# Cross-attention and quantised feed-forward: the opening's work shared out anew, and the second chunk's keys and queries prepared behind the first row maxima

## Chip, cores and metric

One core of one Trainium2 chip. The metric is the device time of one execution in microseconds (us), the median over repeated runs.

## What is computed

Two residual layers over x (64 sequences of 64 tokens, 128 features, so 4,096 tokens) with a context of the same shape:

```python
x = x + xattn(layernorm(x), ctx, ctx)          # 16 heads of 8
x = x + ffn(layernorm(x))                      # 128 -> 512 -> 128, quantised

def xattn(query, key, value, ...):
    q, k, v = proj(query, Wq, bq), proj(key, Wk, bk), proj(value, Wv, bv)
    q = q * cos + rotate_half(q) * sin         # rope, also for k
    k = k * cos + rotate_half(k) * sin
    attn_w = softmax(einsum('bhqd,bhkd->bhqk', q, k) * 8 ** -0.5)
    return (attn_w @ v) @ Wo.T + bo

def ffn(x, ...):                               # both linears quantise input and weight per tensor
    return qlinear(gelu(qlinear(x, w1, b1)), w2, b2)
```

The layer norms have no weights. All matrix products of the attention are float32.

## The kernel before

The tokens are cut into 8 chunks of 512 (8 sequences, four tiles of 128). The attention runs in 16 half-chunk iterations i = 0..15; chunk c is used in iterations 2c and 2c+1. The order of every engine's work is written out by hand, and all engines meet only through semaphores.

**One chunk's preparation.** DVE takes the moments of x (`moments`: four `bn_stats`, four `bn_aggr`), POOL turns them into 1/std and a shift (`moments_of`), and the tiles are normalised into `xn`: by DVE for chunk 0 (`normalise_first`, L870), by ACT for the others (`normalise`, L606). PE transposes `xn` (`turn_x`, L305), ACT copies the result to `xT` (`take_x`, L595), PE projects queries from `xT` or keys from the context (`project`, L297). Rope: DVE shuffles the projection (L849) and multiplies by the cosine (L851), ACT adds the bias to the shuffled one (`bias_turned`, L599), POOL multiplies it by the sine (`by_sine`, L757), and the sum is `rows` (DVE's `first_rows`, L860, for chunk 0; POOL's `rope`, L767, else). `rows` is then spread into four masked copies, one per lane: for chunk 0 by multiplications (DVE L864 and ACT L631, two copies of the keys each; ACT two of the queries, DMAs the other two), for later chunks by four DMAs of the SP queue (`place`, L258). Values: PE's `values` (L316) and ACT's `place_v` (L621) into one of three buffers `v_blk`, which DVE's `zero_v` cleared (a memset of 1,152 columns and two of 64).

**One iteration.** PE `score(i)` (L336) writes scores into banks 0 to 3; DVE `row_max(i)` takes the maxima (two `TENSOR_REDUCE`, L877) and splits them in two bf16 parts (L882, L884); PE `turned_score(i, 0)` and `(i, 1)` (L349) write the transposed scores over the same banks, `turn_max(i)` (L362) turns the maxima, ACT copies them to `mT` (L661), PE `shift(i)` (L370) subtracts them, ACT takes two exponentials (L665), and the next `score` waits for both. `weigh`, `turn_att` and `combine` of iteration i-1 lie in between, and so does the preparation of a chunk to come: in iteration 0, the projection of the second chunk's queries and its values stand behind `shift(0)`.

**The opening before.** PE: `project(K,0,5)`, `turn_x(0)`, `project(Q,0,0)`, `project(K,1,5)`, `values(0)`, six warming products, `score(0)`, the product that makes the attention's bias (bank 7), six warming products, `turn_x(1)`, then the rest of iteration 0. ACT: `take_x(0)`, both `bias_turned`, two constants, `mask(K,2)`, `mask(K,3)`, `mask(Q,0)`, `mask(Q,1)`, `normalise(1)`, `place_v(0)`, `bias_turned(K,1)`, `take_x(1)`, then the loop. Bank 4 takes `turn_x(1)` and then `values(1)`; bank 5 takes projections and `turn_max`.

The shared instruction of the iteration's hand-over, ahead of the functions:

```python
                wait(pe, exp_done, 2 * i)      # score(i): both exponentials of i-1 are through
```

## Time and profile before

| | us |
|---|---|
| median of 3 runs | 186.97 (186.57 to 187.93) |
| profiled execution, device time | 186.54 |
| its span in the trace | 184.8 |
| PE busy | 161.3 (87%) |
| DVE busy | 162.0 (88%) |
| ACT busy | 125.9 (68%) |
| POOL busy | 98.1 (53%) |

The span is the stretch of the trace from the first to the last instruction; 1.7 us of the profiled execution lie outside it. Engines: PE is the matrix engine (PEld its weight loads), DVE the vector engine, ACT the scalar engine, POOL is GpSimd, SP issues the DMAs. Busy shares are averages over stages that differ: here only the first 45 us are of interest, and in them it counts which wait ends last at each hand-over.

### The profile page before, as it was taken

The page shows a single profiled execution, that of the slowest core. Times are in us where ns is not written, and L with a number is a line of the kernel's source. Part 1 is how long each engine was busy: PE and PEld are TensorE (multiplying, and loading weights), DVE is VectorE, ACT ScalarE, POOL GpSimd, SP SyncE. Part 2 cuts the span into 40 slices and gives each one's busy share as a digit, 9 for nine tenths or more (in the row PEclk, how much of TensorE's full clock was granted, in tenths as well). Part 3 has the DMA queues.
Part 4 walks back from the last instruction along what each step waited for, and adds up shares of the span by engine and source line. Part 5 has one row for each costly group of instructions (what it writes and reads, how often), then busy time and mean ns, then how long its engine had stood idle before and what let it go on. Part 6 is the DMA issues. An engine that isn't in the chain of part 4 may idle for free.

```text
span 184.8 us, 8301 instructions
## 1 busy us (share of the span) xinstructions
PE 161.3 (87%) x3507; PEld 110.9 (60%) x3507; DVE 162.0 (88%) x417; ACT 125.9 (68%) x192; POOL 98.1 (53%) x158
## 2 busy tenths in 40 slices
PE   7687999998998999999899999999978785566993
PEld 2244676785866767678576777777746421112792
DVE  5899895989889898898987889999997869997994
ACT  8468778295676848748668574773635699992980
POOL 3272796675856865876686376532305269000900
PEclk9999999999999999999999999999999999997599
DMA  5702233222231212312131101010000000000047
GB/s 188 253 0 82 74 108 82 95 63 67 67 106 46 76 60 63 114 46 75 60 132 60 47 19 60 5 64 4 4 0 5 0 0 0 4 0 0 28 161 268
DMA packets 6997, 11.95 MB, mean 65 GB/s; under 512 B 1392, under 2 KB 1904, under 8 KB 6960
## 3 DMA queue, kind: packets, MB, share of 16 engines
q1 hardware_dynamic: 6960, 11.42, 18.4%
q8 instruction: 28, 0.46, 1.0%
q14 instruction: 9, 0.07, 0.1%
HBM read 5.51 MB, written 2.10 MB: 41 GB/s over the span
## 4 chain that ended last, share of the span: by engine, by line
PE 47%; DVE 35%; issue 8%; ACT 6%; DMA 1%; POOL 1%; DVEq 0%; ACTq 0%
DVE hmax L1104 9%; DVE nmx L877 9%; PE banks L349 8%; PE banks L336 7%; PE banks L384 6%; PE banks L297 5%; PE banks L582 4%; PE banks L316 3%; PE banks L396 3%; PE banks L402 3%; ACT hidden L665 2%; PE banks L370 2%; DVE stats L834 2%; DMA res<-in_x 1%; PE banks L555 1%
## 5 line engine op out<-in xcount | busy, mean ns | idle before, releaser
L877 DVE TENSOR_REDUCE nmx<-banks 128x16 f32<-128x1024 f32 x32 | 37.7, 1218 | 6.2 <-PE banks L336 6.2
L665 ACT ACTIVATE hidden<-banks 128x1024 f32<-128x1024 f32 x32 | 31.0, 1021 | 10.9 <-PE banks L370 10.9
L384 PEld LDWEIGHTS banks<-v_blk,hidden 128*64 128x64 f32 x960 | 29.2, 138 | 5.8 <-issue 5.8
L384 PE MATMUL banks<-v_blk,hidden 128*64 128x18 f32 x960 | 30.7, 212 | 0.0
L349 PE MATMUL banks<-hidden,rows_k 32*64 32x128 f32 x1024 | 22.7, 280 | 3.5 <-DVE nmx L877 2.3
L349 PEld LDWEIGHTS banks<-hidden,rows_k 32*64 32x64 f32 x1024 | 15.3, 131 | 7.5 <-issue 5.8
L336 PE MATMUL banks<-hidden,rows_q 32*64 32x256 f32 x512 | 18.0, 386 | 1.9 <-DVE rows_q L860 1.2
L1104 DVE TENSOR_REDUCE hmax<-hidden 128x1 f32<-128x1024 f32 (+1 forms) x17 | 18.4, 1148 | 1.0 <-ACT hidden L697 1.0
L661 ACT ACTIVATE mT<-banks 128x128 bf16<-128x128 f32 x16 | 4.4, 277 | 20.1 <-PE banks L362 20.1
L697 ACT ACTIVATE hidden<-banks,b1s,s 128x1024 f32<-128x1024 f32 (+1 forms) x17 | 18.0, 1188 | 0.2
L757 POOL TENSOR_TENSOR by_sink<-turnedk,early_sb 128x512 f32<-128x512 f32 x8 | 10.2, 1275 | 10.6 <-ACT turnedk L599 10.6
L757 POOL TENSOR_TENSOR by_sinq<-turnedq,early_sb 128x512 f32<-128x512 f32 x8 | 10.4, 1303 | 8.1 <-ACT turnedq L599 8.1
L430 PE MATMUL banks<-zeros 128*128 128x512 bf16 x43 | 13.1, 439 | 1.4 <-POOL lift L730 1.0
L546 PE MATMUL banks<-xqT,w1q 128*128 128x512 bf16 x32 | 9.0, 377 | 5.9 <-ACT hidden L697 4.5
L772 POOL TENSOR_SCALAR var<-mv 128x2 f32<-128x2 f32 x16 | 3.6, 224 | 19.9 <-DVE mv L915 16.4
L751 POOL TENSOR_TENSOR res<-res,att_bias 128x512 f32<-128x512 f32 x8 | 10.2, 1272 | 6.9 <-DVE nmx_parts L884 6.9
L336 PEld LDWEIGHTS banks<-hidden,rows_q 32*64 32x64 f32 x512 | 10.2, 131 | 5.1 <-issue 3.8
L612 ACT ACTIVATE xn<-res,shift,rstd 128x128 f32<-128x128 f32 x30 | 13.0, 482 | 0.3 <-POOL shift L782 0.2
L402 PEld LDWEIGHTS banks<-mid_sb,attT 128*128 128x128 f32 x60 | 8.6, 190 | 7.4 <-DVE attT L900 7.4
L774 POOL TENSOR_TENSOR rstd<-var,neg_half 128x2 f32<-128x2 f32 x16 | 11.5, 719 | 1.3
L606 ACT ACTIVATE xn<-res,shift,rstd 128x128 f32<-128x128 f32 x28 | 12.0, 484 | 0.2
L820 POOL TENSOR_SCALAR hidden<-hidden,inv_h 128x512 f32<-128x512 f32 x4 | 4.7, 1180 | 13.8 <-DVE inv_h L1116 13.8
(151 smaller groups left out, 351.3 us busy)
## 6 DMA issues: line engine op xcount, KB each, us to landing
res<-in_x SPq DMA_DIRECT2D x8, 256.0 KB, 3.0
hidden<-in_ctxT SPq DMA_DIRECT2D x8, 256.0 KB, 3.7
hidden<-rows_q SPq DMA_DIRECT2D x30, 64.0 KB, 2.1
hidden<-rows_k SPq DMA_DIRECT2D x28, 64.0 KB, 1.9
out<-res SPq DMA_DIRECT2D x6, 256.0 KB, 2.3
late_sb<-in_late SPq DMA_DIRECT2D x1, 578.0 KB, 3.6
out<-res SPq DMA_DIRECT2D x4, 128.0 KB, 1.9
mid_sb<-in_mid SPq DMA_DIRECT2D x1, 385.0 KB, 5.6
```

Source lines behind the costliest of these rows:

```text
L336: mm = nc.tensor.matmul(bank[g][e * SEQ:(e + 1) * SEQ, t * 256:(t + 1) * 256].rearrange("p (l k) -> p l k", l=LANES), rows[Q][u][rows_of(g ...
L349: nc.tensor.matmul(bank[g].rearrange("p (s x q) -> p s x q", s=2, q=SEQ)[h * SEQ:(h + 1) * SEQ, :, 2 * t + e, :], rows[K][u][rows_of(g), t ...
L384: mm = nc.tensor.matmul(bank[6][e * SEQ:(e + 1) * SEQ, (t * PAIRS + j) * VC:(t * PAIRS + j + 1) * VC], probs[i % 2][:, j // 2, j % 2, t, e ...
L402: mm = nc.tensor.matmul(bank[7][:, (1 + t) * P:(2 + t) * P], attT[i % 2][:, t, :], w_o, start=True, stop=True, skip_group_check=True)
L430: nc.tensor.matmul(bank[b].rearrange("p (x n) -> p x n", x=4), zeros[:, :], zeros[:, :].unsqueeze(1).broadcast_to((P, 4, P)), start=True, ...
L606: nc.scalar.activation(xn[c % 2][:, t, :], res[:, g, :], ACT.Identity, bias=shift1[:, g:g + 1], scale=rstd1[:, g:g + 1]).then_inc(xn_ready, 1)
L612: nc.scalar.activation(xn2[:, t, :], res[:, t, :], ACT.Identity, bias=shift2[:, t:t + 1], scale=rstd2[:, t:t + 1]).then_inc(xn2_ready, 1)
L665: nc.scalar.activation(probs[i % 2][:, g:g + 2, :, :, :, :].rearrange("p g s t e q -> p (g s t e q)"), scores[:, g:g + 2, :].rearrange("p ...
L697: nc.scalar.activation(hidden[:, m, first:first + count, :].rearrange("p c n -> p (c n)"), banks[:, UP_BANK[k]:UP_BANK[k] + count, :].rear ...
L757: nc.gpsimd.tensor_tensor(by_sin[n][:, :].rearrange("p (b s) -> p b s", s=SEQ), turned[n][:, :].rearrange("p (b s) -> p b s", s=SEQ), sin_ ...
L877: nc.vector.tensor_reduce(nmx[i % 2][:, g:g + 2, :].rearrange("p g x -> p (g x)"), scores[:, g:g + 2, :].rearrange("p g (x k) -> p (g x) k ...
L1104: nc.vector.tensor_reduce(hmax[:, k:k + 1], hidden[:, m, first:first + count, :].rearrange("p c n -> p (c n)"), X, ALU.max, apply_absolute ...
```

## The change

Chunk 0: DVE normalises only tiles 0 and 1; POOL does tiles 2 and 3 (new semaphore `xn_pool`). POOL, not DVE, clears `v_blk` 1 (first thing) and 2 (behind its two tiles). The masked copies of the first keys: one on DVE, two on ACT (lanes 1 and 2), lane 3 on POOL behind both sine products. DVE's moments of chunk 1 move from between the two ropes to behind `rows_q`, the product for the attention's bias goes ahead of `score(0)` (bank 5), and DVE adds it up before the first maxima.

Chunk 1: `project(K,1)` goes behind `values(0)` and into bank 7. DVE's rope of it comes behind the first maxima and the moments of chunk 2; ACT's `bias_turned(K,1)` comes behind both exponentials of iteration 0. PE's `turn_x(1)` comes behind `shift(0)`, and ACT's `take_x(1)` between the two exponentials of iteration 0. `place_v(0)` goes ahead of `normalise(1)`. POOL's `moments_of(2)` comes ahead of its loop, and `add_bias(0)` in iteration 1.

Core of the diff (semaphore thresholds that only follow from these are left out):

```diff
@@ PE @@
             project(Q, 0, 0)
-            project(K, 1, 5)
             values(0, 6, 0)
             values(0, 6, 1)
-            warm(WARM[1], 7)
+            project(K, 1, 7)
+            warm(WARM[1], 4)
+            pe.wait_ge(bvbc_ready, 1)
+            pe.wait_ge(roped_cos[K], 1)
+            nc.tensor.matmul(bank[5][:, 0:P], bv_bc[:, :], w_o, start=True, stop=True).then_inc(bias_psum, 1)
             for i in range(NH):
...
                 else:
-                    pe.wait_ge(bvbc_ready, 1)
-                    nc.tensor.matmul(bank[7][:, 0:P], bv_bc[:, :], w_o, start=True, stop=True).then_inc(bias_psum, 1)
                     warm(WARM[2], 4)
-                    turn_x(1, 4, 0)
-                    turn_x(1, 4, 1)
...
                 if i:
                     turn_att(i - 1)
+                else:
+                    turn_x(1, 4, 0)
+                    turn_x(1, 4, 1)
                 if c < NCH:
                     project(K if k_turn(i) else Q, c, 5)
@@ ACT @@
+            mask(K, 1)
             mask(K, 2)
-            mask(K, 3)
             mask(Q, 0)
             mask(Q, 1)
+            place_v(0, 6)
             normalise(1, range(TPC))
-            place_v(0, 6)
-            bias_turned(K, 1)
-            take_x(1, 4)
...
                                          scale=SCALE).then_inc(exp_done, 1)
+                    if i == 0 and g == 0:
+                        take_x(1, 4)
+                if i == 0:
+                    bias_turned(K, 1)
@@ POOL @@
+            zero_v(1)
             moments_of(0)
+            normalise_first()
+            zero_v(2)
             pool.wait_ge(early_loaded, 16)
             by_sine(K, 0)
             by_sine(Q, 0)
+            mask(K, 3)
             moments_of(1)
+            moments_of(2)
             for i in range(NH):
...
-                if i == 0:
-                    moments_of(2)
+                if i == 1:
+                    add_bias(0)
@@ DVE @@
             zero_v(0)
             moments(0, 4)
-            zero_v(1)
             normalise_first()
             dve.wait_ge(early_loaded, 16)
             rope(K, 0, 5)
-            moments(4, 4)
             rope(Q, 0, 0)
             first_rows(K)
             mask(K, 0)
-            mask(K, 1)
-            first_rows(Q)
-            rope(K, 1, 5)
             dve.wait_ge(mid_loaded, 16)
             nc.vector.tensor_scalar(bv_bc[:, :], id_sb, 0.0, bv_sb, ALU.mult, ALU.add).then_inc(bvbc_ready, 1)
+            first_rows(Q)
+            moments(4, 4)
+            dve.wait_ge(bias_psum, 1)
+            nc.vector.tensor_tensor(att_bias[:, :], bank[5][:, 0:P], bo_bc, ALU.add).then_inc(att_bias_ready, 1)
             dve.wait_ge(parts_zeroed, 2)
             for i in range(NH):
...
                 row_max(i)
                 if i == 0:
-                    dve.wait_ge(bias_psum, 1)
-                    nc.vector.tensor_tensor(att_bias[:, :], bank[7][:, 0:P], bo_bc, ALU.add).then_inc(att_bias_ready, 1)
                     moments(8, 4)
-                    zero_v(2)
+                    rope(K, 1, 7)
```

## Rows read from the trace of the kernel before

**Rows 1.** Waits, 0 to 24 us: who waited for whom, total, times, longest.

```profile
PE banks L336 <- DVE rows_q L860: 1.2, 1, 1.2
```

**Rows 2.** Timeline of DVE (start us, length us, instruction, count, idle before).

```profile
6.33 1.12 DVE L870 TENSOR_SCALAR xn<-res,mv,rstd 128x128 f32<-128x128 f32 x4
8.65 0.87 DVE L834 BATCH_NORM_STATS2 stats<-res 128x6 f32<-128x128 f32 x4
9.87 0.73 DVE L849 STREAM_SHUFFLE turnedq<-banks 128x512 f32<-128x512 f32 x1
13.56 0.68 DVE L860 TENSOR_TENSOR rows_q<-by_cosq,by_sinq 128x512 f32<-128x512 f32 x1
15.44 0.28 DVE L986 TENSOR_SCALAR bv_bc<-early_sb,mid_sb 128x128 f32<-128x128 f32 x1
15.63 2.35 DVE L877 TENSOR_REDUCE nmx<-banks 128x16 f32<-128x1024 f32 x2
18.24 0.19 DVE L884 TENSOR_TENSOR nmx_parts<-nmx,nmx_parts 128x32 bf16<-128x32 f32 x1
```

**Rows 3.** Timeline of POOL, same columns.

```profile
5.04 1.04 POOL L741 TENSOR_TENSOR rstd<-var,neg_half 128x4 f32<-128x4 f32 x1
11.43 1.52 POOL L757 TENSOR_TENSOR by_sinq<-turnedq,early_sb 128x512 f32<-128x512 f32 x1 [0.77 <-ACT turnedq L599]
14.96 0.20 POOL L745 TENSOR_TENSOR shift<-neg_mean,rstd 128x4 f32<-128x4 f32 x1
```

**Rows 4.** POOL's memset by shape: count, busy us, mean ns, idle before.

```profile
L734 POOL MEMSET hidden<- 128x1024 f32 x1 | 1.0, 952 | 0.0
```

**Rows 5.** Two lines alone: ns min/median/max, first to last start us, forms.

```profile
L864 DVE TENSOR_SCALAR hidden<-rows_k,early_sb x2: 473/890/1306, 11.9 to 13.2; 128x512 f32<-128x512 f32 x2
...
L820 POOL TENSOR_SCALAR hidden<-hidden,inv_h x4: 690/1183/1666, 171.1 to 174.2; 128x512 f32<-128x512 f32 x4
```

**Rows 6.** Timeline of ACT.

```profile
8.05 0.60 ACT L595 ACTIVATE xT<-banks 128x512 f32<-128x512 f32 x1 [2.32 <-PE banks L305]
15.57 1.63 ACT L606 ACTIVATE xn<-res,shift,rstd 128x128 f32<-128x128 f32 x4
19.16 0.60 ACT L595 ACTIVATE xT<-banks 128x512 f32<-128x512 f32 x1
19.65 0.27 ACT L661 ACTIVATE mT<-banks 128x128 bf16<-128x128 f32 x1
20.43 1.94 ACT L665 ACTIVATE hidden<-banks 128x1024 f32<-128x1024 f32 x2 [0.51 <-PE banks L370]
```

**Rows 7.** Timeline of PE: first projection, iteration 0 and the next score.

```profile
5.95 1.10 PE L297 MATMUL banks<-hidden,early_sb 128*128 128x512 f32 x2 [0.68 <-DMA hidden<-in_ctxT]
...
14.34 1.12 PE L336 MATMUL banks<-hidden,rows_q 32*64 32x256 f32 x32 [1.17 <-DVE rows_q L860]
18.25 0.70 PE L349 MATMUL banks<-hidden,rows_k 32*64 32x128 f32 x32 [0.26 <-DMA hidden<-rows_q]
19.98 0.40 PE L370 MATMUL banks<-mT,sel_bf 32*128 32x128 bf16 x16 [0.24 <-ACT mT L661]
20.31 1.13 PE L297 MATMUL banks<-xT,early_sb 128*128 128x512 f32 x2
21.36 1.15 PE L316 MATMUL banks<-early_sb,hidden 128*64 128x64 f32 x32
22.51 1.12 PE L336 MATMUL banks<-hidden,rows_q 32*64 32x256 f32 x32
```

**Rows 8.** Timeline of PE: shift of iteration 1, score and shift of iteration 3.

```profile
27.89 0.40 PE L370 MATMUL banks<-mT,sel_bf 32*128 32x128 bf16 x16
...
38.18 1.12 PE L336 MATMUL banks<-hidden,rows_q 32*64 32x256 f32 x32
...
43.32 0.40 PE L370 MATMUL banks<-mT,sel_bf 32*128 32x128 bf16 x16
```

**Rows 9.** The mask DMAs (L258), 10 to 40 us: issue to landing.

```profile
DMA to landing us min/median/max: 1.7/2.3/3.4
```

More of the change, by code:

```diff
@@ L151, in build @@
             sem("zero_ready"), sem("masks_zeroed"), sem("v_zeroed"), sem("v_fixed"), sem("parts_zeroed"), sem("consts_ready"))
+        xn_pool, v_zeroed_pool, v_fixed_pool = sem("xn_pool"), sem("v_zeroed_pool"), sem("v_fixed_pool")
         bias_psum, bvbc_ready, att_bias_ready = sem("bias_psum"), sem("bvbc_ready"), sem("att_bias_ready")
@@ L292, in project @@
                     pe.wait_ge(roped_cos[1 - n], c if n == K else c + 1)
-                elif c:
-                    pe.wait_ge(roped_cos[K], 1)
                 if b == 5:
                     wait(pe, mT_copied, 2 * c - 2 if n == K else 2 * c - 1)
+                if n == Q and c == 1:
+                    pe.wait_ge(att_bias_ready, 1)
                 nc.tensor.matmul(bank[b], w_qk[n], cT[c] if n == K else xT[c % 2][:, :], start=True,
@@ L300, in turn_x @@
             def turn_x(c, b, part):
-                pe.wait_ge(xn_ready, TPC * c + 2 * part + 2)
+                if c == 0 and part:
+                    pe.wait_ge(xn_pool, 2)
+                else:
+                    pe.wait_ge(xn_ready, TPC * c + 2 * part + (0 if c else 2))
                 if c > 1:
@@ L356, in turn_max @@
                 n, c = roped_in(min(i, NH - 3))
-                pe.wait_ge(roped_cos[n], c + 1)
+                pe.wait_ge(roped_cos[n], c + 1 if i else 1)
+                if i == 0:
+                    pe.wait_ge(att_bias_ready, 1)
                 if i >= NH - 2:
@@ L393, in turn_att @@
                 else:
-                    pe.wait_ge(att_bias_ready, 1)
+                    pe.wait_ge(roped_cos[K], 2)
                 for t in range(2):
@@ L469, in _ @@
                     turn_att(i - 1)
+                else:
+                    turn_x(1, 4, 0)
+                    turn_x(1, 4, 1)
                 if c < NCH:
@@ L616, in place_v @@
                 act.wait_ge(v_psum, c + 1)
-                act.wait_ge(v_fixed, min(2 * c + 2, 6))
+                if c == 0:
+                    act.wait_ge(v_fixed, 2)
+                else:
+                    act.wait_ge(v_fixed_pool, min(2 * c, 4))
                 wait(act, pv_done, 2 * (c - 2))
@@ L667, in _ @@
                                          scale=SCALE).then_inc(exp_done, 1)
+                    if i == 0 and g == 0:
+                        take_x(1, 4)
+                if i == 0:
+                    bias_turned(K, 1)
                 if i + 1 < NH and roped_in(i + 1)[1] < NCH:
@@ L734, in _, with zero_v, normalise_first, mask @@
             nc.gpsimd.memset(masked[1][0][:, 2:4, :], 0.0).then_inc(masks_zeroed, 1)
+            def zero_v(u):
+                nc.gpsimd.memset(v_blk[u][:, :, :, :], 0.0).then_inc(v_zeroed_pool, 1)
+                pool.wait_ge(v_zeroed_pool, u)
+                nc.gpsimd.memset(v_blk[u][0:SEQ, :, :, HD:HD + 1], 1.0).then_inc(v_fixed_pool, 1)
+                nc.gpsimd.memset(v_blk[u][SEQ:P, :, :, VC - 1:VC], 1.0).then_inc(v_fixed_pool, 1)
+                pool.wait_ge(v_fixed_pool, 2 * u)
+            def normalise_first():
+                pool.wait_ge(rstd1_ready, 1)
+                for t in range(2, TPC):
+                    nc.gpsimd.tensor_scalar(xn[0][:, t, :], res[:, t, :], mv1[:, t, 0:1], rstd1[:, t:t + 1],
+                                            ALU.subtract, ALU.mult).then_inc(xn_pool, 1)
+            def mask(n, l):
+                pool.wait_ge(rows_ready[n], 1)
+                nc.gpsimd.tensor_scalar(masked[n][0][:, l, :], rows[n][0][:, :], lanes[:, l:l + 1], 0.0, ALU.mult,
+                                        ALU.add).then_inc(mask_placed[n][0], 16)
             def moments_of(c):
@@ L749, in add_bias @@
                 pool.wait_ge(att_bias_ready, 1)
-                pool.wait_ge(xn_ready, TPC * (c + 1))
+                pool.wait_ge(xn_ready, TPC * (c + 1) - 2)
                 nc.gpsimd.tensor_tensor(tiles_of(res, c), tiles_of(res, c), att_bias[:, :].unsqueeze(1).broadcast_to((P, TPC, P)),
@@ L793, in _ @@
                 pool.wait_ge(split_done, i + 1)
-                if i == 0:
-                    moments_of(2)
+                if i == 1:
+                    add_bias(0)
                 if i % 2 == 1 and (i + 5) // 2 < NCH:
                     moments_of((i + 5) // 2)
-                elif i % 2 == 0:
+                elif i % 2 == 0 and i:
                     add_bias(i // 2)
@@ L868, in normalise_first @@
                 dve.wait_ge(rstd1_ready, 1)
-                for t in range(TPC):
+                for t in range(2):
                     nc.vector.tensor_scalar(xn[0][:, t, :], res[:, t, :], mv1[:, t, 0:1], rstd1[:, t:t + 1],
```

## The prediction

> **What bounds the kernel now.** The page's first part shows PE and DVE nearly equally busy, so no engine's sum decides; the order of hand-overs does. I read next the timeline of iterations 1 and 3: there the loop is a ring that every iteration walks (score, maxima, turned scores, shift, exponentials, next score), and nothing that this change moves lies in iterations 2 to 15. Whatever time the first score of iteration 2 gains or loses is carried to the end of the kernel unchanged. So I follow only the stretch to there, in two parts: from the start to the exponentials of iteration 0, and from these to score(1).
>
> In the first part the waits say who is late: score(0) waits 1.2 us for the first rows of the queries [rows 1], and the first turned scores 0.26 us for the DMAs that spread these rows [rows 7]. The rows of the queries are made at 13.56 although POOL's sine product was through at 12.95 [rows 2, 3]: DVE was still in its second masked copy of the keys [rows 5]. Behind that come score(0) at 14.34, the maxima at 15.63, the turned scores at 18.25, the shift at 19.98 [rows 2, 7]. The shift also waits 0.24 us for ACT, which did the second chunk's bias and copy (through at 19.76) before it came to mT at 19.65 [rows 6, 7].
>
> In the second part the PE is never idle: under the exponentials (20.43 to 22.37) it projects the second chunk's queries and makes its values (20.31 to 22.5), and score(1) starts at 22.51, when both exponentials are through [rows 6, 7]. That cover is what the change touches.
>
> **The change, part by part.**
>
> *Normalising (gain 0.4).* DVE's four tiles start at 6.33, behind the clearing of v_blk, though 1/std was there at 6.08 [rows 2, 3]; they end at 7.45. Without the clearing and with two tiles DVE takes 6.17 to 6.8. POOL's two tiles: an operation that the trace lacks at this size. Nearest is POOL's multiplication of 512 columns, 0.69 us at its fastest and 1.67 at its slowest [rows 5]; a tile of 128 columns is below that, down to the 0.20 of a tiny operation [rows 3]. I take 0.4 each, so 6.1 to 6.9; both ends: 6.5 and, with 0.7 each and DVE held up meanwhile, 7.6. The transposes stand behind the keys' projection, which ends at 7.05 [rows 7], so xT is copied at 7.65 and not at 8.05 [rows 6]: gain 0.4, bounds -0.1 and 0.45.
>
> *Clearing on POOL (nothing).* 1,024 columns took 0.95 us [rows 4], so 1,152 take 1.1 and one clearing with its two small memsets and its waits about 1.6. The first lies between POOL's first memsets (through at 2.1) and the moments at 4.7, where POOL idles; the second from 6.9 to 8.5, ahead of the first sine product, which can't start before 9.0. The cover is 0.5 us thick; tiles of 0.7 us would use it up and delay the keys' rows by 0.1.
>
> *Moments of chunk 1 moved (0.0 to 0.1).* They stood from 8.65 to just ahead of the shuffle at 9.87 [rows 2], about 1.1 us, and would now, with xT 0.4 earlier, be in the way of that shuffle. Moved away they let it come at 9.45. They now stand between rows_q and the maxima: rows_q ends at 13.6, moments 14.7, attention bias (0.3, as the bias column of the same size [rows 2]) 14.95; the maxima can start at 15.0, when score(0) has ended. Just covered. POOL's moments_of(1) follows them: before it ran from 12.95 to 15.16, 2.2 us [rows 3]; now 14.8 to 16.9. ACT normalises chunk 1 behind it in 1.63 us [rows 6], to 18.5.
>
> *One copy on POOL, one less on DVE (gain 0.2).* DVE's first copy took 1,306 ns while POOL's sine product ran, the second 473 ns alone, and that sine product took 1.52 us [rows 3, 5]. So the two engines get in each other's way. The Trainium skill says so too (GPSIMD Engine Reference, Key points): GpSimd shares its SBUF interfaces with VectorE, and contends with instructions in a 2-port mode or with two SBUF inputs. The trace agrees for the copies; by that rule rows_q, with its two inputs in SBUF, and POOL's copy would also slow each other, which is the third rival below. The sum goes on without the rule: sine product 11.0 to 12.5, DVE's copy to 12.8, the bias column (0.28 [rows 2]) to 13.0, rows_q 13.0 to 13.65, gain 0.55 to 0.6. POOL's copy starts at 12.55 and takes 0.69 to 1.67 [rows 5], and I take 1.1, between its fastest and its median: 13.65. Score(0) needs both: 13.75 and not 14.34, gain 0.6. Bounds: 0.3 (POOL's copy at its slowest makes it even 0) and, with no contention at all (DVE copy and column by 12.3, POOL's copy at 0.69), 1.1.
>
> *Maxima, masks, mT.* The DMAs of the query masks leave with rows_q and land 0.6 earlier too, so the turned scores start at 17.65 and the maxima are turned at 18.3 to 18.55. ACT is free at 18.5, so mT is copied at 18.6 instead of 19.65. The shift then waits for the turned scores alone: 19.15 against 19.98, and the exponentials start at 19.6 against 20.43. **Gain of the first part: 0.6 + 0.23 = 0.83.**
>
> *The second chunk's turn behind the shift (loss 1.72).* The second chunk's transposes now come behind the shift, and their copy behind the first exponential. Count from the start E of the exponentials: first exponential to E + 0.92 (half of 1.94), copy of xT to E + 1.5 (0.60), projection of the queries to E + 2.65 (1.05 to the next start), values to E + 3.77 (1.12 to 1.15) [rows 6, 7]. Score(1) stands behind these in PE's order. Before it started at E + 2.05. The 2.2 us of PE work that the exponentials covered now start 1.5 us late, and PE stands idle from E + 0.6 to E + 1.55. Score(1): 19.6 + 3.77 = 23.4 against 22.51, thus 0.9 late.
>
> *Iteration 1 (gain 0.25).* Before, it took 5.38 us from score to shift (22.51 to 27.89); iteration 3, of the same kind, 5.14 (38.18 to 43.32) [rows 7, 8]. Before, ACT's place_v and normalise were late there; now score(1) is later and ACT's (copy of values 23.85 to 25.1, first two tiles to 26.05) come before PE ends weigh at 26.45.
>
> *The late rope of the keys (nothing, thin cover).* DVE ropes chunk 1's keys from 19.1 to 20.4 and the queries' projection, which waits for that, wants it at 21.15. ACT's bias for it comes at 22.05 to 22.75 behind the exponentials, POOL makes rows_k until 25.45, 3.6 us later than before, and then rows_q to 28.05 (before 27.7). The four mask DMAs of the keys are issued from 25.5 to 27.9; landing takes 1.7 to 3.4 us from issue [rows 9], so they land at 29.4 to 30.7. Score(2) wants them at 31.1. The query masks, some 1 us later than before, are wanted by 34.8 and land by 33.7. POOL's moments_of(3) end at 31.4 and ACT wants them at 32.1. All hidden.
>
> **Sum:** -0.83 + 1.72 - 0.25 = +0.64 us on the profiled execution's 186.54, which makes 187.2. The three runs are 186.57, 186.97 and 187.93; the middle of these and the profiled one is 186.8, and 186.8 + 0.64 = **187.4**.
>
> **The rivals.**
>
> 1. *The opening gains more than I take* (0.20). With no contention and POOL's operations at their fastest the first part gains 1.1 + 0.23, and the sum is +0.14; with xT and rows_q each a little better still, it is -0.3 to 0. For it: three of my terms stand on covers that might be waits I overrated. Against: the loss of 1.72 is plain arithmetic of rows. Time 186.5 to 186.9. It becomes faster than before only from a first part that gains over 1.47.
> 2. *The keys' masks come too late for score(2)* (0.08): the other side. Slack is 0.4 to 1.7 us. ACT, POOL and SP form a chain of bias, sine, sum and four issues; if that slips by 2 us and the landing is at its slowest, score(2) waits 1.6 us and the sum is +2.2: 189.0. Slower by over 1% from a slip of about 1.7 us. For it: rows_k is 3.6 us later than before. Against: nothing in its chain queues behind anything long.
> 3. *DVE and POOL block each other* (0.16): copy at 1.67 us, DVE's tiles held up, rows_q slowed. The first part gains 0 to 0.3, the sum is +1.2 to +1.5: 188.1.
>
> Forecast as worked out: 0.56, own range 187.0 to 187.9.
>
> **How the numbers follow.** About 1% (1.87 us) is what a measurement of this kernel can tell from no change. The forecast, rival 1 and rival 3 lie within it but for the noise of runs. Slower by over 1% takes rival 2 in its full size or rival 3 with a slow median: 0.06. Faster by over 1% would need a first part twice as good as its bound: 0.05, for what I don't see. Within: 0.89. The range leaves out rival 2 and the outer half of 1: 186.4 to 188.4.
>
> **What would show it.** Right: score(0) near 13.75, exponentials near 19.6, PE idle about 1 us behind the transposes, score(1) 3.7 to 3.8 us behind the start of the exponentials, 5.1 us from score(1) to its shift, then the old period. Wrong: exponentials before 18.9 (rival 1), a wait of score(2) for a DMA (rival 2), DVE copies or rows_q over 1 us and exponentials after 20.1 (rival 3), or a score(1) less than 3 us behind the exponentials' start.

## The result and the profile after

| | before | after |
|---|---|---|
| median, 20 runs each (us) | 186.97 (186.15 to 190.84) | 189.17 (187.88 to 193.12) |
| ratio after/before, 95% interval | | 1.0097 [1.0072, 1.0123] |
| profiled execution, its span | 186.54, 184.8 | 189.98, 188.2 |
| score(0), score(1), score(2) start | 14.34, 22.51, 30.42 | 14.90, 24.26, 32.31 |
| start E of the first exponentials | 20.43 | 20.55 |

The kernel became about 1.8 us slower (0.0097 of 187). That is small, but the interval of the ratio leaves out no change; the time forecast was 187.4, its range ended at 188.4, and the median lies beyond it. The executions that ran far above the medians showed a lower granted clock; the ratios leave them out.

The page of the kernel after: total busy times, and the clock row of its 40 slices.

```profile
span 188.2 us, 8301 instructions
PE 162.6 (86%) x3506; PEld 111.8 (59%) x3507; DVE 159.9 (85%) x408; ACT 125.7 (67%) x192; POOL 103.1 (55%) x167
PEclk9999999999999999999999999999969999998599
```

POOL is 5 us busier than before (98.1) and DVE 2.1 us less: the work did move. Neither decides. The timeline of PE after, from score(0) to score(2); it answers to [rows 7, 8]:

```profile
14.90 1.12 PE L340 MATMUL banks<-hidden,rows_q 32*64 32x256 f32 x32
...
18.69 0.70 PE L353 MATMUL banks<-hidden,rows_k 32*64 32x128 f32 x32 [1.27 <-DVE nmx L913]
...
20.10 0.40 PE L376 MATMUL banks<-mT,sel_bf 32*128 32x128 bf16 x16
20.43 0.66 PE L309 MATMUL banks<-early_sb,xn 128*128 128x128 f32 x4
22.12 1.12 PE L298 MATMUL banks<-xT,early_sb 128*128 128x512 f32 x2 [1.03 <-ACT xT L603]
23.18 1.15 PE L320 MATMUL banks<-early_sb,hidden 128*64 128x64 f32 x32
24.26 1.12 PE L340 MATMUL banks<-hidden,rows_q 32*64 32x256 f32 x32
...
29.77 0.40 PE L376 MATMUL banks<-mT,sel_bf 32*128 32x128 bf16 x16
...
32.31 1.12 PE L340 MATMUL banks<-hidden,rows_q 32*64 32x256 f32 x32
```

The hole of 1.03 us ahead of L298 is the loss that the prediction named: PE waits for the copy of xT, which stands between the exponentials on ACT:

```profile
8.36 0.60 ACT L603 ACTIVATE xT<-banks 128x512 f32<-128x512 f32 x1 [2.64 <-PE banks L309]
...
20.55 1.02 ACT L674 ACTIVATE hidden<-banks 128x1024 f32<-128x1024 f32 x1 [0.64 <-PE banks L376]
21.48 0.59 ACT L603 ACTIVATE xT<-banks 128x512 f32<-128x512 f32 x1
21.95 1.03 ACT L674 ACTIVATE hidden<-banks 128x1024 f32<-128x1024 f32 x1
```

Score(1) comes 3.71 us behind E (before 2.08). What is missing is the opening's gain. Timelines of DVE and POOL after, for [rows 2] and [rows 3]:

```profile
6.03 0.66 DVE L906 TENSOR_SCALAR xn<-res,mv,rstd 128x128 f32<-128x128 f32 x2 [1.58 <-POOL rstd L772]
...
12.26 1.30 DVE L900 TENSOR_SCALAR hidden<-rows_k,early_sb 128x512 f32<-128x512 f32 x1
13.49 0.72 DVE L1017 TENSOR_SCALAR bv_bc<-early_sb,mid_sb 128x128 f32<-128x128 f32 x1
14.12 0.68 DVE L896 TENSOR_TENSOR rows_q<-by_cosq,by_sinq 128x512 f32<-128x512 f32 x1
...
16.19 2.36 DVE L913 TENSOR_REDUCE nmx<-banks 128x16 f32<-128x1024 f32 x2 [0.15 <-PE banks L340]
...
28.09 0.83 DVE L920 TENSOR_TENSOR nmx_parts<-nmx,nmx_parts 128x32 bf16<-128x32 f32 x1
```

```profile
6.10 1.67 POOL L759 TENSOR_SCALAR xn<-res,mv,rstd 128x128 f32<-128x128 f32 x2
7.71 1.05 POOL L750 MEMSET v_blk<- 128x1152 f32 x1
...
9.74 1.27 POOL L788 TENSOR_TENSOR by_sink<-turnedk,early_sb 128x512 f32<-128x512 f32 x1 [0.45 <-ACT turnedk L607]
11.76 1.53 POOL L788 TENSOR_TENSOR by_sinq<-turnedq,early_sb 128x512 f32<-128x512 f32 x1 [0.74 <-ACT turnedq L607]
13.27 0.86 POOL L764 TENSOR_SCALAR hidden<-rows_k,early_sb 128x512 f32<-128x512 f32 x1
...
27.62 1.26 POOL L798 TENSOR_TENSOR rows_q<-by_cosq,by_sinq 128x512 f32<-128x512 f32 x1
```

Three things stand out. POOL's two tiles take 1.67 us, not 0.8. The bias column takes 0.72 and not 0.28. And in iteration 1 DVE's split of the maxima, 0.19 everywhere else, takes 0.83.

The sum of the prediction beside the two profiled executions:

| term | predicted | measured |
|---|---|---|
| first part, start to E | -0.83 | +0.12 |
| second chunk's turn, E to score(1) | +1.72 | +1.63 |
| iteration 1, score(1) to shift(1) | -0.25 | +0.13 (5.51 against 5.38) |
| sum | +0.64 | +1.88 |

The first input reaches the core at slightly different times in each execution: DVE's first `bn_stats` starts at 3.48 before and at 3.29 after. Where kernels are compared below, "from arrival" means times counted from that start. So counted, score(0) is 0.75 later than before (11.61 against 10.86), E 0.31 and score(2) 2.08. Each trace is one execution, and PE makes pauses of some tenths of a microsecond in it for which nothing is shown as the releaser, at places that differ from execution to execution. One of them lies in the 5.38 us of the kernel before: its first turned scores of iteration 1 took 0.94 us, where 0.70 is usual.

```profile
26.23 0.94 PE L349 MATMUL banks<-hidden,rows_k 32*64 32x128 f32 x32
```

The span grew by 3.4 us, of which the sum explains 1.9. Some 0.3 lie in iteration 3 (score(3) to score(4) 7.98 us, before 7.68, with PE idle for 0.60 ahead of its transposes and nothing shown as its releaser; the run m2 below, with the same program up to the idle stretch near the end, took 7.68 there), and about 1.0 around 140 us, where this one execution had a lower granted clock. The window 122 to 142 us of the kernel after (columns: window, its length, busy times with counts of PE, PEld, DVE, ACT, POOL, granted clock, DMA share, GB/s), against a clock of 1.00 there before:

```profile
122.00:142.00 20.00, 18.19 (x473) 13.56 (x467) 17.73 (x54) 9.86 (x17) 5.94 (x14) 0.91 0.05 16
```

This part belongs to the execution, not to the change. The +1.8 us of the median comparison is of the size of the opening's 1.9.

### The profile page after: what moved, and what is told of

Read it like the earlier page. It is cut to its first block, busy times and chain, and to the rows that moved or that the text cites. A ratio compares the mean times of both kernels' runs of the same rounds, so it can differ in the third digit from the quotient of the medians.

```text
span 188.2 us, 8301 instructions
## 1 busy us (share of the span) xinstructions
PE 162.6 (86%) x3506; PEld 111.8 (59%) x3507; DVE 159.9 (85%) x408; ACT 125.7 (67%) x192; POOL 103.1 (55%) x167
## 3 DMA queue, kind: packets, MB, share of 16 engines
HBM read 5.51 MB, written 2.10 MB: 40 GB/s over the span
## 4 chain that ended last, share of the span: by engine, by line
PE 53%; DVE 31%; issue 6%; ACT 5%; POOL 2%; DMA 1%; DVEq 0%; ACTq 0%; POOLq 0%
DVE hmax L1137 9%; PE banks L353 9%; PE banks L390 8%; PE banks L340 8%; DVE nmx L913 8%; PE banks L298 6%; PE banks L590 4%; PE banks L320 4%; PE banks L402 3%; PE banks L408 3%; ACT hidden L674 3%; PE banks L376 2%; DMA res<-in_x 1%; DVE stats L870 1%; PE banks L563 1%
## 5 line engine op out<-in xcount | busy, mean ns | idle before, releaser
L353 PE MATMUL banks<-hidden,rows_k 32*64 32x128 f32 x1024 | 23.4, 288 | 4.4 <-DVE nmx L913 3.6
```

Source lines behind the costliest of these rows:

```text
L353: nc.tensor.matmul(bank[g].rearrange("p (s x q) -> p s x q", s=2, q=SEQ)[h * SEQ:(h + 1) * SEQ, :, 2 * t + e, :], rows[K][u][rows_of(g), t ...
```

## Experiments

The diffs show the core of each edit; semaphore waits and increments that only follow from it are left out.

### The second chunk's turn alone

The kernel before with only the transposes of chunk 1 behind `shift(0)` and their copy between the exponentials.

```diff
                 else:
                     warm(WARM[2], 4)
-                    turn_x(1, 4, 0)
-                    turn_x(1, 4, 1)
...
                 if i:
                     turn_att(i - 1)
+                else:
+                    turn_x(1, 4, 0)
+                    turn_x(1, 4, 1)
...
             bias_turned(K, 1)
-            take_x(1, 4)
...
+                    if i == 0 and g == 0:
+                        take_x(1, 4)
```

> The kernel before with one part of the change alone: the second chunk's transposes behind shift(0), their copy between the two exponentials of iteration 0. Theory 'cover': the second chunk's projection and values lose the cover of the exponentials; score(1) starts 3.7 us behind the first exponential instead of 2.1, the exponentials start 0.2 earlier (mT no longer waits for the copy), and the kernel takes 1.2 to 1.5 us more than before (188.2 to 188.5). Rival 'opening': the loss of the changed kernel sits in its opening, and this one is within 0.4 us of before.

Ratio to before 1.0015 [0.9963, 1.0067]: by time alone undecided, with the expected 1.2 us just inside the interval. I go by the trace. PE in this kernel:

```profile
19.61 0.40 PE L370 MATMUL banks<-mT,sel_bf 32*128 32x128 bf16 x16
...
21.63 1.13 PE L297 MATMUL banks<-xT,early_sb 128*128 128x512 f32 x2 [1.03 <-ACT xT L596]
...
23.77 1.12 PE L336 MATMUL banks<-hidden,rows_q 32*64 32x256 f32 x32
```

The exponentials start at 20.06, so score(1) stands at E + 3.71, the same as in the kernel after, with the same hole of 1.03. From the first turned scores to the shift it takes 1.42 us and not 1.73: the freed mT gives 0.31 (0.23 predicted). Score(1) to shift(1) takes 5.19, close to the 5.14 predicted. Score(2) is 1.17 later from arrival. So this one edit, net of what it frees, accounts for about 1.2 of the 2.08 us; the other 0.9 are the rest of the change.

### The opening: who is slow there?

First, only the two POOL tiles, put into the kernel before (its clearing of v_blk 1 on DVE stays):

```diff
+            pool.wait_ge(rstd1_ready, 1)
+            for t in range(2, TPC):
+                nc.gpsimd.tensor_scalar(xn[0][:, t, :], res[:, t, :], mv1[:, t, 0:1], rstd1[:, t:t + 1],
+                                        ALU.subtract, ALU.mult).then_inc(xn_pool, 1)
...
-                for t in range(TPC):
+                for t in range(2):
```

> The kernel before with one part of the change alone: GpSimd normalises tiles 2 and 3 of chunk 0. Theory 'fixed cost': a tile with two per-partition scalars takes GpSimd 0.8 us whatever its 128 columns, so the copy of xT starts 2.3 us or more behind the first tile's start instead of 1.7, and the kernel is 0.2 to 0.5 us slower than before. Rival: VectorE's clearing of v_blk 1 was what held GpSimd and the copy up; the tiles take 0.4 each and xT is 0.3 earlier.

Ratio 1.0006 [0.9972, 1.0040]; POOL in its trace:

```profile
6.07 1.60 POOL L791 TENSOR_SCALAR xn<-res,mv,rstd 128x128 f32<-128x128 f32 x2
```

From arrival xT, score(0) and score(1) are each 0.33 later than before (xT at 4.90 against 4.57): the split, meant to gain, loses, even without the clearing moved away. In this kernel, whose order in iteration 1 is that of the kernel before, score(1) to shift(1) takes 5.14 us (22.71 to 27.85).

Then the other direction: the kernel after with its four tiles back on DVE. In the first form POOL cleared v_blk 2 beside them.

```diff
             moments_of(0)
-            normalise_first()
             zero_v(2)
...
-                for t in range(2):
+                for t in range(TPC):
```

> The changed kernel with all four tiles of chunk 0 normalised by VectorE again. Theory 'GpSimd's tiles': its two tiles (1.67 us) make xT 0.3 late where 0.4 early was expected; without them xT is copied at 7.7 instead of 8.36, rows_q comes at 13.5 instead of 14.12, and the kernel gains 0.5 to 0.7 us on the changed one. Rival 'queue behind': the later contention takes the gain back, and rows_q stays within 0.2 us of 14.1.

It ran at 1.0276 [1.0188, 1.0364], which answers another question than mine. DVE's tiles took 1.63 us beside POOL's memset (1.12 alone [rows 2]), and PE's projections ran at half speed; PE and DVE:

```profile
6.41 2.05 PE L298 MATMUL banks<-hidden,early_sb 128*128 128x512 f32 x2 [0.52 <-DMA hidden<-in_ctxT]
10.06 2.08 PE L298 MATMUL banks<-xT,early_sb 128*128 128x512 f32 x2 [0.75 <-ACT xT L600]
...
6.09 1.63 DVE L902 TENSOR_SCALAR xn<-res,mv,rstd 128x128 f32<-128x128 f32 x4 [1.57 <-POOL rstd L769]
```

A projection takes 1.10 us in the kernel before [rows 7]. Later its clock row shows 5 in three slices, too, and all four executions took 192.67 us or more. I count nothing of this run for the tiles, and repeated it with the clearing behind `moments_of(1)`:

```diff
             moments_of(0)
-            normalise_first()
-            zero_v(2)
...
             moments_of(1)
+            zero_v(2)
             moments_of(2)
```

> The changed kernel with all four tiles of chunk 0 on VectorE and GpSimd's clearing of v_blk 2 moved behind the moments of chunk 1, so that nothing of GpSimd runs beside the tiles. Theory: the tiles take 1.12 us again and not 1.63 as beside the clearing; xT is copied 4.4 us behind the first statistics instead of 5.1, rows_q and score(0) come 0.6 earlier, and score(2) 0.3 to 0.7 us earlier unless the masks of the second keys hold it. Rival: the late masks hold score(2), and nothing of the 0.6 arrives there (less than 0.2).

```profile
6.21 1.12 DVE L902 TENSOR_SCALAR xn<-res,mv,rstd 128x128 f32<-128x128 f32 x4 [1.57 <-POOL rstd L769]
```

Ratio 1.0065 [1.0034, 1.0095], where after has 1.0097; the intervals overlap. From arrival, xT is at 4.62 (after 5.07) and score(0) at 11.15 (after 11.61): DVE alone with four tiles is 0.46 us faster than DVE and POOL with two each. Only 0.10 of that reaches E in this execution (17.16 against 17.26), because the first turned scores waited for the DMAs of the query masks. What was expected of score(2) can't be read: PE's granted clock was 0.57 from 20 to 28 us.

### Why a tile costs POOL 0.8 us

I first thought of a fixed cost of an operation with two per-partition scalars. In an idle stretch of POOL near the kernel's end, two forms at three widths:

```diff
+            for k, n in ((0, P), (1, 2 * P), (2, CH)):
+                nc.gpsimd.tensor_scalar(scratch[:, k, 0:n], xs[:, 0:n], mv1[:, 0, 0:1], rstd1[:, 0:1], ALU.subtract, ALU.mult)
+            for k, n in ((0, P), (1, 2 * P), (2, CH)):
+                nc.gpsimd.tensor_scalar(scratch[:, k, 0:n], xs[:, 0:n], lanes[:, 0:1], 0.0, ALU.mult, ALU.add)
```

> The changed kernel with six more operations of GpSimd in the stretch in which it idles (before the hidden layer is scaled): subtract and multiply with two per-partition scalars over 128, 256 and 512 columns, then multiply and add with one per-partition scalar and a constant over the same. Theory 'fixed cost': the two-scalar form takes about 0.8 us at 128 columns, nearly as much as the other at 512 (0.7 to 0.86), because a second scalar or the subtraction costs and not the width. Rival 'contention': alone it takes 0.4 at 128 columns, and 0.8 came from VectorE's work beside it. The kernel's time stays within 0.3 us of the changed one.

The two lines by themselves (ns min/median/max, which here are the three widths):

```profile
L864 POOL TENSOR_SCALAR scratch<-xn,mv,rstd x3: 809/1224/2074, 159.8 to 161.8; 128x128 f32<-128x128 f32 x1, 128x256 f32<-128x256 f32 x1, 128x512 f32<-128x512 f32 x1
L868 POOL TENSOR_SCALAR scratch<-xn,early_sb x3: 370/477/696, 164.0 to 164.8; 128x128 f32<-128x128 f32 x1, 128x256 f32<-128x256 f32 x1, 128x512 f32<-128x512 f32 x1
```

The fixed cost falls: the slopes are (2074 - 809)/384 = 3.3 ns a column against (696 - 370)/384 = 0.85. Two things differ between the forms, though: the second scalar, and the subtraction. So each alone:

```diff
+                nc.gpsimd.tensor_scalar(scratch[:, k, 0:n], xs[:, 0:n], mv1[:, 0, 0:1], rstd1[:, 0:1], ALU.mult, ALU.add)
...
+                nc.gpsimd.tensor_scalar(scratch[:, k, 0:n], xs[:, 0:n], mv1[:, 0, 0:1], 1.0, ALU.subtract, ALU.mult)
...
+                nc.gpsimd.tensor_tensor(scratch[:, k, 0:n], xs[:, 0:n], scratch[:, 3, 0:n], ALU.add)
```

> As m1_pool_sizes with other forms over 128 and 512 columns: multiply and add with two per-partition scalars, subtract and multiply with one such scalar and a constant, and a sum of two tensors. Theory 'second scalar': the two-scalar form costs 3.3 ns a column whatever the operations (0.8 and 2.1 us), the one-scalar form 0.85 ns (0.37 and 0.70). Rival 'subtraction': the two-scalar multiply and add is cheap (0.70 at 512) and the one-scalar subtract dear (2.1).

```profile
L864 POOL TENSOR_SCALAR scratch<-xn,mv,rstd x2: 447/606/766, 160.8 to 161.2; 128x128 f32<-128x128 f32 x1, 128x512 f32<-128x512 f32 x1
L868 POOL TENSOR_SCALAR scratch<-xn,mv x2: 732/1367/2002, 162.1 to 162.8; 128x128 f32<-128x128 f32 x1, 128x512 f32<-128x512 f32 x1
```

With two scalars and no subtraction a tile takes 0.45 us, with one scalar and a subtraction 0.73, and 512 columns 0.77 against 2.00. It is the subtraction that is dear on POOL, not the second scalar. In the kernel, then: the kernel after, with DVE negating the four means (one tiny operation) and POOL adding instead of subtracting.

```diff
+            nc.vector.tensor_scalar(neg_mean1[:, 0:TPC], mv1[:, 0:TPC, 0], -1.0, None, ALU.mult).then_inc(neg_ready, 1)
...
-                nc.gpsimd.tensor_scalar(xn[0][:, t, :], res[:, t, :], mv1[:, t, 0:1], rstd1[:, t:t + 1],
-                                        ALU.subtract, ALU.mult)
+                nc.gpsimd.tensor_scalar(xn[0][:, t, :], res[:, t, :], neg_mean1[:, t:t + 1], rstd1[:, t:t + 1],
+                                        ALU.add, ALU.mult)
```

> The changed kernel with GpSimd's two tiles written without a subtraction: VectorE negates the four means in its idle time, and GpSimd adds and multiplies with two per-partition scalars. Theory 'subtraction': a tile takes 0.45 us instead of 0.8, both 0.9 instead of 1.67; xT is copied 4.4 to 4.5 us behind the first statistics instead of 5.07, rows_q and score(0) come 0.5 to 0.6 earlier than in the changed kernel. Rival 'shared port': the tiles stay at 0.7 or more because VectorE works on its two beside them.

POOL, DVE and PE in its trace:

```profile
6.26 0.94 POOL L761 TENSOR_SCALAR xn<-res,neg_mean,rstd 128x128 f32<-128x128 f32 x2
...
12.77 0.85 POOL L766 TENSOR_SCALAR hidden<-rows_k,early_sb 128x512 f32<-128x512 f32 x1
12.99 0.72 DVE L1021 TENSOR_SCALAR bv_bc<-early_sb,mid_sb 128x128 f32<-128x128 f32 x1
14.40 1.12 PE L341 MATMUL banks<-hidden,rows_q 32*64 32x256 f32 x32
```

From arrival, xT comes 0.68, score(0) 0.67 and score(2) 0.67 us earlier than in the kernel after (4.39, 10.94, 28.35 against 5.07, 11.61, 29.02). Score(0) is then within 0.1 of the kernel before: the tiles are repaired, and the rest of the opening's edits still gain nothing. The ratio is 1.0072 [1.0031, 1.0113] against after's 1.0097: the right way, but the intervals overlap, so the gain is shown by the trace and not by the times.

### DVE and POOL in each other's way

What is left is the bias column, 0.72 us also in this run. It ends 0.09 us behind POOL's copy (13.71 against 13.62). I moved it, with the moments of chunk 1, into DVE's idle stretch between the two ropes, once with the late turn and once with the turn early as before.

```diff
             rope(K, 0, 5)
+            moments(4, 4)
+            nc.vector.tensor_scalar(bv_bc[:, :], id_sb, 0.0, bv_sb, ALU.mult, ALU.add).then_inc(bvbc_ready, 1)
             rope(Q, 0, 0)
...
             mask(K, 0)
-            nc.vector.tensor_scalar(bv_bc[:, :], id_sb, 0.0, bv_sb, ALU.mult, ALU.add).then_inc(bvbc_ready, 1)
             first_rows(Q)
-            moments(4, 4)
```

> The changed kernel with VectorE's moments of chunk 1 and the bias column put into its idle gap between the two ropes (8.5 to 10.2 us). Theory 'contention': the column took 0.72 us because it ran against GpSimd's masked copy; here it takes 0.28, rows_q comes at 13.6, score(0) at 14.3 (GpSimd's copy ends last), and the kernel gains 0.4 to 0.6 us on the changed one. Rival: rows_q itself is slowed by GpSimd's copy (over 1 us instead of 0.68), and nothing is gained.

> As a2_fill_gap, and the second chunk's transposes and their copy ahead of the turned scores of iteration 0 again, as in the kernel before. Theory 'cover': score(1) starts 2.1 us behind the first exponential, which itself is no later than 20.0; 1.4 to 1.8 us less than a2_fill_gap, and 0.2 to 0.8 us less than before. Rival 'opening': no more than 0.5 us less than a2_fill_gap.

The first, ratio 1.0107 [1.0056, 1.0157]: the column now ran beside POOL's sine product and took 0.99, and POOL's copy became the last; DVE, POOL and PE:

```profile
10.34 0.99 DVE L1015 TENSOR_SCALAR bv_bc<-early_sb,mid_sb 128x128 f32<-128x128 f32 x1
...
14.32 1.38 POOL L764 TENSOR_SCALAR hidden<-rows_k,early_sb 128x512 f32<-128x512 f32 x1
15.85 1.12 PE L340 MATMUL banks<-hidden,rows_q 32*64 32x256 f32 x32 [1.82 <-POOL hidden L764]
```

The second, ratio 1.0063 [1.0011, 1.0116]: the column met no POOL operation and took 0.26, but POOL's copy took 1.37 beside DVE's `rows_q`, and score(0) waited 1.00 for it:

```profile
9.71 0.26 DVE L1013 TENSOR_SCALAR bv_bc<-early_sb,mid_sb 128x128 f32<-128x128 f32 x1
...
13.65 0.68 DVE L894 TENSOR_TENSOR rows_q<-by_cosq,by_sinq 128x512 f32<-128x512 f32 x1
...
14.95 1.12 PE L340 MATMUL banks<-hidden,rows_q 32*64 32x256 f32 x32 [1.00 <-POOL hidden L762]
```

I had expected both to make the opening faster, and the second to beat the kernel before by 0.2 to 0.8 us. From arrival score(0) came 0.70 later than in the kernel after in the first and only 0.14 earlier in the second, and E was later in both: the copy on POOL takes the bias column's place as the last. The pair also shows who pays. DVE's one-input operations are drawn out until POOL is through: the column by the sine product or the copy, DVE's own copy (1.30, 0.47 alone [rows 5]) by the sine product. With the two-input `rows_q` beside POOL's one-input copy it is the other way round: it started 0.2 us behind POOL's copy in both runs, kept its 0.68, and the copy grew from 0.86 to 1.37 or 1.38. The Trainium skill (SBUF — State Buffer, SBUF: two separate sides) says that DVE, in a 2-port mode or with two SBUF inputs against a GpSimd operation that reads SBUF, shares a port pair with GpSimd, which whoever starts first holds for the whole instruction, while the other blocks. The trace agrees for the column, which ends at 11.33 in the first of these runs, 0.08 behind the sine product. It does not agree for `rows_q`, which started second and was not held up; the measurement decides. DVE's split of the maxima in iteration 1, with two inputs and started second beside POOL's `rows_q`, was held up, so DVE's inputs alone don't tell who pays.

With the turn early, score(1) came at E + 2.71, not + 2.08, since the late rope of the keys (through at 21.38) still held up the queries' projection. With that rope ahead of the moments of chunk 2 as well:

```diff
-                    moments(8, 4)
                     rope(K, 1, 7)
+                    moments(8, 4)
```

> As a3_gap_early_turn, with VectorE's rope of the second keys ahead of its moments of chunk 2. Theory 'two covers': in a3 score(1) came 2.71 us behind the first exponential and not 2.08 because the queries' projection waited for the keys' rope (VectorE until 21.4); here it comes 2.1 us behind it, 0.6 us less than a3. Rival: something else of the PE's queue holds score(1), and the 2.7 stays.

Score(1) stands at E + 2.08 (23.09 behind 21.01), so the whole 1.63 are given back by undoing the turn and the rope. The kernel did not profit, ratio 1.0072 [1.0027, 1.0117]:

```profile
31.64 1.12 PE L340 MATMUL banks<-hidden,rows_q 32*64 32x256 f32 x32 [0.78 <-DMA hidden<-rows_k]
```

Iteration 1 now lasts 8.55 us from score to score; iteration 3 before took 7.68. POOL's `moments_of(2)` stands ahead of the keys' sine product and waits for the moments now moved back (21.60), so the keys' copies gain nothing on the kernel after (issued from 26.28, there from 26.33), and the last of them took 3.5 us to land, there 1.9. A step moved on one engine was paid on the next queue.

### Iteration 1

POOL's `rows_q` of chunk 1 runs beside the split of the maxima. The kernel after, with that one held until the split is through:

```diff
                 wait(pool, shifted, 2 * (c - 1))
+                if n == Q and c == 1:
+                    pool.wait_ge(split_done, 2)
```

> The changed kernel with one wait more: GpSimd's sum of the second queries' rows (iteration 1) waits until VectorE has split the maxima of iteration 1. Theory 'port': the split took 0.83 us in the changed kernel because GpSimd's sum, later than before, was reading two tensors at the same time; here it takes 0.19, iteration 1 lasts 7.4 to 7.5 us instead of 8.05 from score(1) to score(2), 0.6 us less in all. Rival: the 0.83 us has another cause, it stays, and so does the 8.05.

```profile
28.23 0.19 DVE L922 TENSOR_TENSOR nmx_parts<-nmx,nmx_parts 128x32 bf16<-128x32 f32 x1
...
32.38 1.12 PE L340 MATMUL banks<-hidden,rows_q 32*64 32x256 f32 x32 [0.55 <-DMA hidden<-rows_k]
```

The split takes 0.19 again and score(1) to shift(1) 5.14 us (24.39 to 29.53), which is the predicted value. But score(2) now waits 0.55 us for a DMA of the keys' copies: the interval to it is 7.99 and not 7.68. The ratio is 1.0053 [1.0014, 1.0093]. The four copies were issued no later than in the kernel after (the last at 24.8 from arrival in both), where it landed after 1.9 us; here it took 4.0. So this wait is one slow landing met by a thin cover, and not the chain of engines that rival 2 had in mind. To take both away, the keys' chain was made earlier on top of this edit: rope ahead of the moments, and ACT's bias between mT and the exponentials.

```diff
+                if i == 0:
+                    bias_turned(K, 1)
                 act.wait_ge(shifted, i + 1)
...
-                if i == 0:
-                    bias_turned(K, 1)
...
-                    moments(8, 4)
                     rope(K, 1, 7)
+                    moments(8, 4)
```

> a4_apart with the second keys' rope earlier: VectorE's part ahead of the moments of chunk 2, ScalarE's bias between the first mT and the exponentials. Theory 'late masks': in a4 score(2) waited 0.55 us for the DMAs of the second keys' masks, which left 3.6 us later than in the kernel before; here they leave over 1 us earlier, score(2) waits for no DMA and comes 7.6 to 7.8 us behind score(1) instead of 8.0, 0.3 us less in all. Rival: score(2) is held by something else and the 8.0 stays.

Score(1) to score(2) is 7.68 (24.17 to 31.85) with no wait for a DMA. That is 0.37 less than in the kernel after, and all of it is the split: there score(1) to shift(1) took 0.37 too long, and the copies had landed 2.3 us before score(2). It doesn't last: score(3) comes 8.43 us later (7.75 is normal), at 40.28 against 40.06 in the kernel after, and the ratio is 1.0085 [1.0045, 1.0126]. The 0.68 lie in the shift of iteration 2, which took 1.08 us and not 0.40, with a pause of PE inside for which nothing is shown as the releaser:

```profile
37.77 0.29 PE L376 MATMUL banks<-mT,sel_bf 32*128 32x128 bf16 x6 [0.45 <-issue]
```

### A version that keeps what gains

POOL does have idle time: ahead of the first moments, and from `moments_of(1)` to the second sine products. The kernel before, with both clearings there, and DVE's second copy of the keys on ACT; tiles, turn and rope stay as before.

```diff
@@ POOL @@
+            zero_v(1)
             moments_of(0)
...
             moments_of(1)
+            zero_v(2)
@@ ACT @@
+            mask(K, 1)
             mask(K, 2)
@@ DVE @@
-            zero_v(1)
...
-            mask(K, 1)
...
-                    zero_v(2)
```

> The kernel before with only those parts of the change that cost no cover: GpSimd clears v_blk 1 first thing and v_blk 2 behind the moments of chunk 1, and ScalarE, not VectorE, makes the second masked copy of the first keys. Theory: VectorE's tiles start 0.2 earlier, rows_q no longer waits for its second copy (score(0) at 13.8 to 14.0 instead of 14.34), the second queries' shuffle comes 0.5 earlier in iteration 0, so iteration 1 loses 0.2 less; 0.4 to 0.9 us faster than before. Rival: ScalarE's third copy (0.6 us) takes the place of VectorE's, score(0) and the time stay within 0.2 us.

> f2_clear_on_pool once more, for its interval. From the trace: 0.3 to 0.7 us faster than before; if it is noise, the ratio lies on the other side of 1.

Ratios 0.9980 [0.9946, 1.0015] and, repeated on another chip, 0.9971 [0.9941, 1.0000]. PE in the second run:

```profile
13.77 1.12 PE L337 MATMUL banks<-hidden,rows_q 32*64 32x256 f32 x32 [0.85 <-ACT hidden L635]
...
22.13 1.12 PE L337 MATMUL banks<-hidden,rows_q 32*64 32x256 f32 x32
```

From arrival, score(0) is 0.46 and score(2) 0.51 us earlier than before (10.40 and 26.43 against 10.86 and 26.94). Of the 0.46, 0.13 lie ahead of xT (clearing) and 0.33 behind it. Half a microsecond is 0.27% of 187, which is what both ratios show, but neither interval leaves out no change; the gain is shown by the two traces. One step more, ACT's bias of the second keys between mT and the exponentials, to free mT:

```diff
-            bias_turned(K, 1)
             take_x(1, 4)
...
+                if i == 0:
+                    bias_turned(K, 1)
                 act.wait_ge(shifted, i + 1)
```

> f2_clear_on_pool with ScalarE's bias of the second keys moved from ahead of the first mT into the gap between mT and the exponentials. Theory: in f2 the first shift waited 0.55 us for mT, which stood behind bias and copy; here mT is copied as soon as the maxima are turned, the bias lies in a stretch where ScalarE idled 0.5 us, the exponentials start 0.4 to 0.5 us earlier than in f2, and the kernel is 0.8 to 1.3 us faster than before. Rival: the bias (0.72 us) is longer than the gap and the later sine product holds up the masks; no more than 0.2 us of it arrives.

Ratio 0.9954 [0.9904, 1.0004], but its trace has score(1) at E + 2.08 and then 8.53 us to score(2); score(2) stands at 30.80, later than without this step (29.79). E came no earlier from arrival (16.72, without the step 16.68). In iteration 1 DVE's split met POOL's sine product of the second queries (26.10 to 27.37), which came 1.3 us later from arrival than without the step, and took 1.32 us:

```profile
26.10 1.32 DVE L899 TENSOR_TENSOR nmx_parts<-nmx,nmx_parts 128x32 bf16<-128x32 f32 x1
```

It is the contention of the section above once more, with another POOL operation. The ratio looks better than the trace allows and its interval is wide; I don't count it as a gain.

## Why the prediction was wrong

**The loss: right.** The second chunk's turn was put at +1.72 and cost 1.63, with the hole of 1.03 us on PE that the text described; the edit alone reproduces E + 3.71, and undoing turn and rope gives E + 2.08.

**"Normalising (gain 0.4)": the term that failed most.** The nearest row was a multiplication, 0.69 us at 512 columns [rows 5]; the text went below it to 0.4 a tile. The operation is a subtraction and a multiplication, and took 0.81. Its own bound for a tile, 0.7, was too low as well: xT was copied at 8.36 where 7.65 was predicted and 8.15 was the worst bound. Taking the subtraction away brought 0.68 us back.

**"One copy on POOL, one less on DVE (gain 0.2)": mis-sized, in part.** Counted from arrival, score(0) missed the prediction by 1.34 us. Of these 0.68 are the subtraction, 0.44 stand on the bias column (0.72 instead of 0.28, beside POOL's copy), and 0.22 lie ahead of xT; most of these are the start of POOL's tiles, 2.81 us behind arrival where the sum has 2.62. The 0.68 were tested; the 0.44 are read from the durations. They could not be got back by moving the column: where it took 0.26, POOL's copy decided and score(0) gained 0.14. POOL's copy itself at 0.86 was cheaper than the 1.1 taken.

**What came back.** 0.20 us between score(0) and E more than predicted: 0.12 of it because the turned scores no longer wait for the query masks' DMAs (0.26 before [rows 7]), only for the maxima, and 0.09 between turned scores and shift. With x 0.19 us earlier in this execution, 1.34 becomes 0.95: the first part gave +0.12 and not -0.83.

**Covers.** Clearing on POOL was hidden: its sine product still waited 0.45 us for ACT. The moved moments were covered: the maxima wait 0.15 for PE behind them. Freeing mT gave 0.31, in the kernel with the turn alone, where 0.23 was expected.

**"Iteration 1 (gain 0.25)": failed twice.** There was nothing to gain: the text put the 5.38 us before down to ACT, but ACT waited 0.98 us for PE ahead of its mT there, and the 0.24 above 5.14 is PE's pause within the first turned scores; with the old order and the two POOL tiles alone the iteration takes 5.14. And there was something to lose, on which the sum has no term: it lasted 5.51, because POOL's `rows_q`, later than before, met the split. Without that meeting it is 5.14. Against an unpaused kernel before, then, the change costs some 0.2 us more than the 1.88 of the table.

**"The late rope of the keys (nothing, thin cover)": held in this kernel.** The masks were issued where predicted relative to E, landed in 1.9 us at most, and score(2) did not wait. The cover is as thin as said: with a landing of 4.0, longer than the 3.4 of [rows 9], score(2) waited 0.55 us in another run.

**The rivals.** Rival 3, blocking between DVE and POOL, had the right sign and the right place for the column, and its +1.2 to +1.5 was nearer to the measured +1.88 than the forecast; it didn't have the subtraction, which is not contention: the same 0.81 was measured for it in POOL's idle stretch near the kernel's end. Rival 2 is nearest by its number (+2.2, 189.0), but by luck: the kernel after has no wait of score(2) for a DMA. Rival 1 was wrong. The range ended at 188.4, which left rival 2 out and ran to just above rival 3; the slow tile lay beyond its own bound, the drawn-out column and the split stood in no bound, and all three came at once.

## What to carry to other kernels

Price an operation that moves to another engine by its own arithmetic, not by a row of the same width with another operation: on POOL an add in place of a subtract made a tile of 0.81 us one of 0.45. Before a step leaves the shadow of a long operation, write down what work lay in that shadow; here 2.2 us of PE work lost 1.6 us of cover, more than the 0.46 us that the best opening measured here gained. And give POOL work only where DVE does nothing that it can meet (memsets ahead of the first moments), then look at what stands behind it in its queue.

## What the runs showed of the hardware

- POOL's tensor_scalar with a subtraction costs 3.3 ns a column (0.81, 1.22 and 2.07 us at 128, 256 and 512), with multiply and add 0.85 ns (0.37, 0.48, 0.70). The Trainium skill (GPSIMD Engine Reference, Engine selection) has one-input operations at roughly line rate; at 512 columns the multiply-and-add takes 1.5 times DVE's 0.47, the subtraction 4.4 times, so the trace does not agree for the subtraction.
- A tiny operation can be held up as long as a large one: the split of 32 columns took 0.83 instead of 0.19 us, ending 0.04 behind POOL's `rows_q`, and in another kernel 1.32 us, ending 0.05 behind POOL's sine product.
- POOL's memset drew DVE's tiles out from 1.12 to 1.63 us, though it reads nothing.
- PE paused for 0.2 to 0.9 us at places where the trace shows nothing that it waited for, in some executions and not in others with the same program up to there (ahead of the transposes of iteration 3: 0.60 in the kernel after, 0.88 in m1, none in m2).
- One 64 KB mask DMA, issued at the same place of the kernel, landed after 1.9 us in one execution and after 4.0 in another.
- In one kernel PE's float32 projections took 2.05 us instead of 1.10 in the first 12 us, while the granted clock recorded for 0 to 20 us was 1.00. Its cause was not followed.
